# Graph kernel: row masks worked out during the zero fill, node order reversed, message scatters last

### What does this kernel compute?

```python
# first layer, residual and layer norm
x1  = relu(mean over node and its neighbours of x  @ W1 + b1)
x2  = relu(mean over node and its neighbours of x1 @ W2 + b2)
x   = layernorm(x + concat(x1, x2) @ Wout + bout)
# second layer, residual and layer norm
msg = relu(x[src] + edge_attr)
agg = segment_sum(msg, dst)
x   = layernorm(x + relu(((1 + eps) * x + agg) @ V1 + c1) @ V2 + c2)
```

### What does the change do?

The counts for both index lists are made at the start, before the dense steps: TensorE spreads one tile's row of indices over all partitions into a PSUM bank, and VectorE compares, masks and sums it in one instruction. The row numbers of all tiles are then written at once. Node groups go from the last to the first, in the first layer as in the last stage, the need table is turned round with them, and all message scatters come after the last `put_y`, from the last edge tile to the first. GpSimd helps with the final scaling from step 90 on instead of 76. In VectorE's programs, `equal` is split into its three instructions and these are put between others.

```diff
-    A2_AT = (8, 13, 18, 22, 26, 29, 30, 31)
-    HELPED = 76
+    HELPED = 90
...
-                    sp.dma_start(xt[g.slot][:, :, :], x4[g.k]).then_inc(xt_in[g.slot], 16)
+                    sp.dma_start(xt[g.slot][:, :, :], x4[FULL - g.k]).then_inc(xt_in[g.slot], 16)
...
-                    sp.dma_start(four[g.slot][:, :, :], a24[g.k]).then_inc(xt_in[g.slot], 16)
+                    sp.dma_start(four[g.slot][:, :, :], a24[FULL - g.k]).then_inc(xt_in[g.slot], 16)
...
             def add_messages(s):
 
                 sums_ready(2, s)
-                if s.k:
-                    pool.wait_ge(a2_added, 16 * W * s.k)
+                if s.k < G - 1:
+                    pool.wait_ge(a2_added, 16 * W * (G - 1 - s.k))
...
                 put_y(edge(k))
-                if k in A2_AT:
-                    add_messages(edge(A2_AT.index(k)))
-            for k in range(len(A2_AT), G):
+            for k in reversed(range(G)):
                 add_messages(edge(k))
...
+            def count_earlier(n, k):
+
+                wait(dve, pM, G * n + k + 1)
+                wait(dve, dCount, G * n + k)
+                for c in range(W):
+                    ins = v.scalar_tensor_tensor(out=junk[c], in0=bank_m(n, k)[:, 0:W * P], scalar=raw[n][:, W * k + c:W * k + c + 1],
+                                                 in1=earlier[:, c, :], op0=ALU.is_equal, op1=ALU.mult,
+                                                 accum_out=rows[n][:, k, c:c + 1])
+                ins.then_inc(dCount, 1)
...
+            dve.wait_ge(pool_id, 2)
+            for n in range(2):
+                for k in range(G):
+                    count_earlier(n, k)
+                first_rows(n)
+                if n == 0:
+                    write_src_rows()
+
             dve.wait_ge(w_in, 16 * W_LOADS)
...
+                    def part(c):
+                        lagging(lambda d: equal(ph, d, c, seq(ph, d) - 1 - ph), s, -1, G)
+
                     if ph == 1:
+                        lagging(lambda d: add_a0(1, d), s, -1, G)
                         lagging(add_b1, s, 1, G)
-                        lagging(lambda d: add_a0(1, d), s, -1, G)
                     if g:
-                        dense_1(g)
+                        dense_1(g, lambda: part(0))
+                    else:
+                        part(0)
...
-                    if ph == 0:
-                        lagging(lambda d: count_earlier(0, d), s, -1, G)
-                    else:
+                    if ph == 1:
                         lagging(lambda d: mean(1, d), s, -1, G)
...
             def step2(s):
+
+                def part(c):
+                    lagging(lambda d: equal(2, d, c, 2 * G + max(d.k - L, 0)), s, -1, G)
+
                 lagging(inverse_e, s, 3, G)
                 lagging(add_a1, s, 1, G)
+                lagging(add_bout_e, s, 2, G)
                 lagging(normalise_e, s, 3, G)
-                lagging(add_bout_e, s, 2, G)
                 lagging(add_c2e, s, 3, G)
+                part(0)
                 lagging(message, s, 3, G)
-                lagging(lambda d: equal(2, d, 2 * G + max(d.k - L, 0)), s, -1, G)
                 lagging(residual_e, s, 2, G)
-                lagging(lambda d: count_earlier(2, d), s, -1, G)
+                for c in range(1, W):
+                    part(c)
                 lagging(statistics_e, s, 2, G)
-                lagging(lambda d: mask_rows(2, d), s, -1, G)
                 lagging(lambda d: add_a0(2, d), s, -1, G)
                 lagging(moments_e, s, 2, G)
-                lagging(lambda d: add_spare(2, d), s, -1, G)
                 lagging(lambda d: invert_degree(2, d), s, -1, G)
-                lagging(lambda d: write_rows(2, d), s, -1, G)
                 lagging(lambda d: mean(2, d), s, -1, G)
...
+            def row_to_all(n, k):
+
+                wait(pe, dCount, max(G * n + k - 1, 0))
+                for c in range(W):
+                    ins = mm(bank_m(n, k)[:, c * P:(c + 1) * P], ident[0:T, W * k + c:W * k + c + 1].broadcast_to([T, P]),
+                             rows_f[n], start=True, stop=True)
+                ins.then_inc(pM, 1)
+
+            for n in range(2):
+                for k in range(G):
+                    row_to_all(n, k)
             pe.wait_ge(w_in, 16 * W_LOADS)
```

More of the change, by code:

```diff
@@ L214, in gnn @@
         xbe = a0_dst[W]
-        count, masked, row1 = (sb(n, [P, W]) for n in ("count", "masked", "row1"))
-        junk = {0: [V[c][:, :, :].rearrange("p c d -> p (c d)") for c in range(W)],
-                2: [a0_dst[c][:, :, :].rearrange("p c u -> p (c u)")[:, 0:W * P] for c in range(W)]}
+        rows = [V[n][:, 0, 0:T].rearrange("p (g c) -> p g c", c=W) for n in range(2)]
+        junk = [V[2 + c][:, :, :].rearrange("p c d -> p (c d)") for c in range(W)]
         deg, inv = (ring(n, [P, W, 1]) for n in ("deg", "inv"))
@@ L227, in gnn @@
         weight_i, weight = sb("weight_i", [G, 1], I32), sb("weight", [G, 1])
-        least, need_f, need_i = sb("least", [G, 1]), sb("need_f", [P, 1]), sb("need_i", [P, 1], I32)
+        most, need_f, need_i = sb("most", [G, 1]), sb("need_f", [P, 1]), sb("need_i", [P, 1], I32)
         need_row = bounds_i[0:1, :]
@@ L235, in gnn @@
         sd, rs, nm = (ring(n, [P, 4], slots=RD) for n in ("sd", "rs", "nm"))
-        bT, bH1, bH2, bY, bE1, bE2, bU = (bank(n) for n in ("bT", "bH1", "bH2", "bY", "bE1", "bE2", "bU"))
+        bT, bH1, bH2, bY, bE1, bE2, bU, bM = (bank(n) for n in ("bT", "bH1", "bH2", "bY", "bE1", "bE2", "bU", "bM"))
         rb_in, gathered, added, y_put, ea_in = (sems(n) for n in ("rb_in", "gathered", "added", "y_put", "ea_in"))
@@ L242, in gnn @@
         xs_got = sems("xs_got")
-        a2_added, need_out, need_in, groups_in_sb, bounds_ok, dLeast, dReach, pReach, dNeed, dBound = (sem(n) for n in (
-            "a2_added", "need_out", "need_in", "groups_in_sb", "bounds_ok", "dLeast", "dReach", "pReach", "dNeed", "dBound"))
+        a2_added, need_out, need_in, groups_in_sb, bounds_ok, dMost, dReach, pReach, dNeed, dBound = (sem(n) for n in (
+            "a2_added", "need_out", "need_in", "groups_in_sb", "bounds_ok", "dMost", "dReach", "pReach", "dNeed", "dBound"))
         dC, dCe, pC2, dC2, oNd = (sem(n) for n in ("dC", "dCe", "pC2", "dC2", "oNd"))
@@ L253, in gnn @@
             "pT", "p1", "p2", "pY", "aT", "a1", "a2", "aS", "aN", "dX", "dR", "dSt", "dMv", "dRs", "dNm"))
-        (dS, dCount, dMask, dRow, dSi, pU, aU) = (sem(n) for n in (
-            "dS", "dCount", "dMask", "dRow", "dSi", "pU", "aU"))
+        (dS, pM, dCount, dMask, dRow, dSi, pU, aU) = (sem(n) for n in (
+            "dS", "pM", "dCount", "dMask", "dRow", "dSi", "pU", "aU"))
         (dDeg, dInv, dAgg, pTe, aTe, pXe, dPre, aV) = (sem(n) for n in (
@@ L268, in dims @@
         def dims(g):
-            return (LP, LJ) if g.is_any(NG - 1) else (P, 4)
+            return (LP, LJ) if g.is_any(0) else (P, 4)
         def groups_in(slot):
@@ L299, in between, with bank_m @@
             return [dense(PRE + DENSE0 + n) for n in range(MID)]
-        def nth(ph, d):
-            return (G if ph == 2 else 0) + d.k + 1
+        def bank_m(n, k):
+            return (bU, bM)[(G * n + k) % 2]
         def stand_alone(eng):
@@ L329, in load_x @@
             def load_x(g):
-                if g.is_any(ND - 1):
+                if g.is_any(0):
                     sp.dma_start(xt[g.slot][0:LP, 0:LJ, :], x_last).then_inc(xt_in[g.slot], 16)
                 else:
-                    sp.dma_start(xt[g.slot][:, :, :], x4[g.k]).then_inc(xt_in[g.slot], 16)
+                    sp.dma_start(xt[g.slot][:, :, :], x4[FULL - g.k]).then_inc(xt_in[g.slot], 16)
             def store_y(g):
                 wait(sp, dC, g.k + 1)
-                if g.is_any(ND - 1):
+                if g.is_any(0):
                     sp.dma_start(y_last, yd[g.slot][0:LP, 0:LJ, :]).then_inc(y_out[g.slot], 16)
                 else:
-                    sp.dma_start(y4[g.k], yd[g.slot][:, :, :]).then_inc(y_out[g.slot], 16)
+                    sp.dma_start(y4[FULL - g.k], yd[g.slot][:, :, :]).then_inc(y_out[g.slot], 16)
             def next_x(g):
@@ L455, in load_y @@
             def load_y(g):
-                if g.is_any(NG - 1):
+                if g.is_any(0):
                     sp.dma_start(xt[g.slot][0:LP, 0:LJ, :], y_last).then_inc(xt_in[g.slot], 16)
                 else:
-                    sp.dma_start(xt[g.slot][:, :, :], y4[g.k]).then_inc(xt_in[g.slot], 16)
+                    sp.dma_start(xt[g.slot][:, :, :], y4[FULL - g.k]).then_inc(xt_in[g.slot], 16)
             def load_a2(g):
@@ L475, in store_out @@
                     sp.wait_ge(oNp, g.k - HELPED + 1)
-                if g.is_any(NG - 1):
+                if g.is_any(0):
                     sp.dma_start(out_last, yd[g.slot][0:LP, 0:LJ, :]).then_inc(y_out[g.slot], 16)
                 else:
-                    sp.dma_start(out4[g.k], yd[g.slot][:, :, :]).then_inc(y_out[g.slot], 16)
```

(89 more changed lines are left out.)

### What does the profiler show before the change?

One profiled execution on the slowest core, in us unless ns is written; L12 is line 12 of the kernel. 1 busy time (PEld: TensorE's weight loads), 2 busy tenths in 40 slices (PEclk: granted clock), 3 DMA queues, 4 the chain that ended last, 5 costly groups with the idle time before them and its releaser, 6 DMA issues.

```text
span 1489.9 us, 24957 instructions
## 1 busy us (share of the span) xinstructions
PE 1099.7 (74%) x6919; PEld 868.3 (58%) x6919; DVE 1025.4 (69%) x4295; ACT 791.1 (53%) x1812; POOL 1047.4 (70%) x849
## 2 busy tenths in 40 slices
PE   0500399999985798898985378767767398899997
PEld 0300377777763677676775266556565275577775
DVE  1310299999964576667765489778777277899997
ACT  0300267676754466566663144444344167789986
POOL 6777577888877787777776777888877755445423
PEclk9955699999998899999998598888888689999999
DMA  7999877777667678887778333434432478999996
GB/s 271 414 417 417 299 155 156 157 152 149 145 136 181 160 194 204 220 217 205 197 183 193 74 106 108 107 93 108 109 94 66 106 207 243 265 297 310 307 300 204
DMA packets 216253, 295.09 MB, mean 198 GB/s; under 512 B 24678, under 2 KB 140948, under 8 KB 212532
## 3 DMA queue, kind: packets, MB, share of 16 engines
q1 hardware_dynamic: 155924, 234.03, 46.7%
q0 software_dynamic: 60192, 59.46, 24.0%
HBM read 136.46 MB, written 156.94 MB: 197 GB/s over the span
## 4 chain that ended last, share of the span: by engine, by line
POOL 42%; issue 19%; DMA 17%; DVE 10%; SPq 7%; PE 3%; ACT 1%; POOLq 0%; DVEq 0%
POOL sums_a_a L566 18%; DMA sums_a_a<-U,to_a 9%; POOL x_dst L550 6%; SPq L352 6%; POOL table_y L625 5%; POOL sums_a L575 5%; POOL x_src L534 4%; POOL a_dst L542 4%; DMA xt<-in_x 3%; DVE st L866 3%; DVE yd L857 2%; DMA x_dst<-sums_a 2%; DMA dst_as_float<-V 1%; DVE mv L875 1%; DMA x_dst<-sums_a_a,src_i 1%
## 5 line engine op out<-in xcount | busy, mean ns | idle before, releaser
L566 POOL DMA_INDIRECT sums_a_a<-U,to_a x198 | 330.7, 1670 | 106.0 <-issue 50.6
L670 ACT ACTIVATE yd<-yd,nm,rs 128x128 f32<-128x128 f32 x662 | 273.4, 481 | 0.9 <-DVE nm L888 0.9
L575 POOL DMA_INDIRECT sums_a<-x_src,dst_i x99 | 159.3, 1609 | 124.2 <-DMA sums_a<-x_src,dst_i 101.4
L866 DVE BATCH_NORM_STATS2 st<-yd 128x6 f32<-128x128 f32 (+1 forms) x782 | 167.9, 276 | 0.1
L1211 PE MATMUL bY<-wos,x1T 128*128 128x128 f32 (+1 forms) x782 | 154.5, 280 | 12.8 <-DVE yd L857 11.5
L1233 PEld LDWEIGHTS bU<-V,S 128*128 128x128 f32 x1188 | 147.1, 200 | 25.5 <-ACT V L721 18.4
L1233 PE MATMUL bU<-V,S 128*128 128x128 f32 x1188 | 151.4, 284 | 9.6 <-ACT V L721 9.0
L1211 PEld LDWEIGHTS bY<-wos,x1T 128*128 128x128 f32 (+1 forms) x782 | 125.8, 195 | 48.4 <-issue 47.0
L1211 PE MATMUL bY<-wos,x2T 128*128 128x128 f32 (+1 forms) x782 | 153.9, 279 | 0.0
L550 POOL DMA_INDIRECT x_dst<-sums_a_a,src_i x99 | 126.2, 1275 | 31.8 <-issue 28.0
L1190 PEld LDWEIGHTS bT<-ident,xt 128*128 128x128 f32 x391 | 49.8, 143 | 149.9 <-DMA xt<-in_x 97.9
(11 more groups left out here) (124 smaller groups left out, 2595.4 us busy)
## 6 DMA issues: line engine op xcount, KB each, us to landing
sums_a_a<-x_src SPq DMA_DIRECT2D x28, 1848.0 KB, 50.4
xt<-in_x SPq DMA_DIRECT2D x97, 256.0 KB, 5.0
table_y<-yd SPq DMA_DIRECT2D x97, 256.0 KB, 2.8
xt<-table_y SPq DMA_DIRECT2D x97, 256.0 KB, 3.9
x_dst<-sums_a SPq DMA_DIRECT2D x97, 256.0 KB, 4.0
out<-yd SPq DMA_DIRECT2D x97, 256.0 KB, 3.6
sums_a<-zeros SPq DMA_DIRECT2D x29, 768.0 KB, 6.0
rb<-src_as_float SPq DMA_DIRECT2D x66, 192.0 KB, 4.5
```

The source lines that it names most:

```text
L566: pool.indirect_dma_start(out=C_units, out_offset=rows_of(index, W * s.k + c), in_=UU[s.slot][:, c, :], in_offset=None, compute_op=ALU.add ...
L575: pool.indirect_dma_start(out=A2, out_offset=rows_of(to_a2, W * s.k + c), in_=x_src[:, W * s.k + c, :], in_offset=None, compute_op=ALU.add ...
L670: ins = nc.scalar.activation(y[0:p, q, :], y[0:p, q, :], ACT.Identity, scale=rs[g.slot][0:p, q:q + 1], bias=nm[g.slot][0:p, q:q + 1])
L866: ins = v.bn_stats(st[0:p, q, :], y[0:p, q, :])
```

### What were the times without the change?

| what | value |
|---|---|
| median of 3 runs | 1494.16 us (1489.4 to 1495.79) |
| profiled execution, its time and its span | 1491.61 us, 1489.9 us |
| busy PE / DVE / ACT / POOL | 1099.7 / 1025.4 / 791.1 / 1047.4 us |
| zero fill until the first table add of GpSimd | 0 to 177.8 us |
| `ph` 0, `ph` 1, `ph` 2, last stage (rounded) | 178-490, 490-840, 840-1180, 1180-1490 us |
| chain that ended last, by engine | POOL 42%, issue 19%, DMA 17%, DVE 10% |
| DVE waits for A2 rows between 1170 and 1300 us | 35.4 us in 14 waits |

### What was predicted before the run?

The prediction took GpSimd to set the pace of the edge stage from 840 to 1170 us. Its terms, 42 + 7 - 7 - 25 = 17 us saved, gave 1477 us, range 1448 to 1502.

### Faster or slower?

New time over old: 0.9735, so faster.

The changed kernel took 1452.61 us (median of 4 runs, 1446.46 to 1457.83) against 1491.78 us: 39 us less, ratio 0.9735, 95% interval 0.9686 to 0.9783. The prediction said 1477 us, 17 us less: the right way, but less than half of the gain.

What follows compares the result with a forecast made beforehand.

Steps and rivals of the forecast that it cites:

- GpSimd's saving in the third edge stage: Edge stage 840 to 1170 us: 24 early message scatters leave GpSimd's path, 24 x 1.9 = 46 us, taken as 42 us.
- 7 us for less contention: First edge stage: the counts leave VectorE, but serial table adds bind, so less contention saves perhaps 7 us.
- GpSimd sets the third edge stage, VectorE follows: Edge stage 840 to 1170 us: GpSimd almost never free; VectorE has some 20% left and loses 54 us of counts.
- the counts fit into the fill: Before the first dense steps: 198 counts, about 125 us, in mostly idle VectorE time; 7 us charged for a later start.
- the last stage gives some back: Final stage: all 33 scatter tiles follow the last row write, 334 us against 309 before, minus 25 us.
- The slower case: Edge stage stays bound by TensorE and ScalarE (10 us saved), counts overrun fill by 20 us: about 1515 us; slower chance 0.21.

### Why was the prediction right in its way and wrong in its size?

The 39 us have two causes of about equal size. Moving the counts ahead and the message scatters to the end took the kernel from about 1492 to 1472.6 us when VectorE's order was left as it was. The rest came from the new order of VectorE's adds in the third edge stage. With it GpSimd's 84 gathers there took 1029 ns each, and with nothing but three adds put back to back again, all with both inputs in SBUF, they took 1248 ns and the kernel 1474.9 instead of 1452.6 us. Of the 20.8 us by which that stage differs, 18.4 lie in the length of these gathers; GpSimd's waits for VectorE in it were about equal (15.8 and 16.3 us).

- **The step that failed: GpSimd's saving in the third edge stage was taken as 24 scatters of 1.9 us, rounded down to 42 us, and nothing more.** The other instructions of GpSimd were taken at a fixed price. They had none: its 84 gathers cost 1315 ns each before and 1029 ns after, 24 us in all, because many of them had been held by runs of VectorE instructions with two SBUF inputs. The stage lost 63.4 us. With the old VectorE order and everything else changed it lost 41.8 us; the parting of the adds was the part left at zero. (The forecast did grant 7 us for less contention, but in the first edge stage, which gained 2.9 us.)
- **That 42 met 41.8 us so well is luck.** With the old VectorE order, 48 us of scatters were gone and GpSimd's other instructions were 5 us shorter, but its waits grew by some 10 us, most of them for VectorE before the last row writes. The forecast named no such wait; it rounded 46 down to 42 us.
- **The sign of the long gathers was in the profile before.** The gathers of the third stage stood at 1275 ns there, the gathers of the second stage at 1033 and those of x at 964 to 1055 ns. All fetch 128 rows on one engine, and the quickest of each kind took 0.94 to 0.95 us although their rows differ in length.
- **Right: GpSimd sets the third edge stage, VectorE follows.** With the counts alone moved ahead, VectorE had 193 instead of 240 us of work there, the stage was only 6 us shorter, and the kernel went from about 1492 to 1488.8 us.
- **Right: the counts fit into the fill.** The first table add came at 178.8 instead of 177.8 us, where 7 us had been charged. A count had been priced at 0.63 us, which the rows of the kernel before (0.55 us) do not show; it took 0.61 us.
- **Right in kind: the last stage gives some back.** All 33 scatter tiles now lie in it, 9.3 us apart, and VectorE waited 19.4 us for the last of them; the stage grew by 17.9 us, where 25 had been charged. With eight tiles scattered early again the third stage was 41 us longer, the last 26 us shorter, and the whole 12 us slower.
- **Not seen: the second edge stage lost 14.2 us in the profiled execution.** There the add of b1 was put behind an add that waits for gathered rows; ScalarE's wait for its result went from 30 to 77 us. With these two put back, the stage took 336.7 instead of 348.9 us and the kernel 1446.6 us at the median, an interval that overlaps that of the changed kernel.

So the sum forecast 17 us without the new order, and the kernel without it gained 20 us, though the fill, the first and the last stage each came out 4 to 6 us beside their terms. (The slower case, put at 1515 us, adds up to 1522 us by its own terms.) What the forecast left out is the new order: 21.6 us saved in the third stage, and about 12 us of it lost again in the second.

The parts of the first half are not additive. The counts alone saved 3 us, the reversed order with the late scatters alone 9 us, both together 20 us; why they do more together is not fully shown. The reversed order without the late scatters, and GpSimd's later help with the final scaling, were not measured by themselves.

### What carries over to other kernels?

When an engine sets a stage, compare the mean duration of each of its instructions with the same instruction in other stages: a longer mean can be a wait inside the instruction, and the timelines of the other engines beside a long and a short one show for what. Where GpSimd issues indirect gathers on the path, as here, don't let VectorE run several instructions with two SBUF inputs in a row: put one with a PSUM or single input between them. Here that cost no work and was worth 21 us of a 276 us stage. When instructions are moved for that, look at what each waits for, or the move buys a new wait, as here in the second edge stage.

### What was unexpected of the hardware?

A GpSimd gather of 0.95 us stretched to 2.4 us, at most 2.7 us, beside three VectorE adds with both inputs in SBUF. In the third stage of the five kernels in which these adds run back to back, 127 gathers began between 0.15 us ahead of the three and their end. Of these, 93 ended 0.81 to 0.87 us after the last add, 13 ended 1.1 us after it, and 21, all begun 0.26 to 0.28 us into the first add, ended 0.82 to 0.84 us after that first one. The 46 that began 0.19 us or more ahead of the adds and still ran when these began were not held (0.96 to 1.06 us). So it is the start of a gather that meets the adds or misses them.

What runs just after a gather's start tells the kinds of VectorE instruction apart. Over the third stage of all eight kernels, 134 gathers had only an add with one PSUM input beside them 0.1 us after their start, and took 0.94 to 0.99 us; 55 had an equality instruction, with one SBUF tensor, and took 0.95 us at the median, 1.14 us at most; 16 had a count and took 1.17 to 1.33 us. Row writes by GpSimd in the same stage moved less (1024 to 997 ns).

The Trainium skill, "SBUF — State Buffer", section "Who interferes with whom", says that a VectorE instruction with two SBUF inputs contends with a GpSimd instruction that reads SBUF, and that one with at most one SBUF input outside the two-port modes does not. The trace agrees, with 2.40 us beside three such adds, 1.29 us beside one, and 0.94 to 0.99 us beside an add with one PSUM input. The same section of the Trainium skill lists `tensor_tensor` as not having stalled transfers in a probe; here it held the issue of gathers, so for this case the measurement decides. Which read of the gather is held (its list of rows would be one) no run here shows.
